# Seven value products and sums of an attention stage move from GpSimd to VectorE

**Profiler page.** How to read it: one execution, slowest core, us unless ns; L and a number is a source line. 1 busy time by engine, 2 the same in 40 slices (tenths; PEclk the granted TensorE clock), 3 DMA queues, 4 the chain that set the end, 5 groups by cost and what they waited for, 6 DMA issues and landing times.

```text
span 692.2 us, 10942 instructions
## 1 busy us (share of the span) xinstructions
PE 554.3 (80%) x3774; PEld 488.6 (71%) x3774; DVE 567.0 (82%) x986; ACT 304.2 (44%) x559; POOL 252.6 (36%) x198
## 2 busy tenths in 40 slices
PE   5879799899979979988997997993254147777994
PEld 5879689788968968988896896883133135555762
DVE  5997986897798698689779869858968999787496
ACT  6664456445546445654654644542020123333332
POOL 4540620350160062025016006205953987375112
PEclk9999999999999999999999999995555658596898
DMA  8910000000000000000000000018000000000001
GB/s 296 303 55 1 1 9 32 0 0 8 30 0 8 30 0 8 30 0 0 8 30 0 8 30 0 8 43 314 0 0 0 1 0 0 1 0 1 1 16 46
DMA packets 10084, 22.80 MB, mean 33 GB/s; under 512 B 1344, under 2 KB 4680, under 8 KB 10064
## 3 DMA queue, kind: packets, MB, share of 16 engines
q1 hardware_dynamic: 10064, 22.55, 9.3%
HBM read 16.91 MB, written 5.64 MB: 33 GB/s over the span
## 4 chain that ended last, share of the span: by engine, by line
PE 50%; DVE 36%; issue 10%; ACT 2%; DMA 1%; SPq 0%; DVEq 0%; ACTq 0%
DVE h_lo L931 5%; DVE state L984 4%; PE pu L295 4%; PE pu L297 4%; PE pu L296 4%; PE pg L295 4%; PE acc L295 4%; DVE qs_lo L375 4%; DVE hidden L946 4%; PE acc L296 3%; PE acc L297 3%; PE pg L297 3%; PE pg L296 3%; PE r L1632 2%; DVE kv L992 2%
## 5 line engine op out<-in xcount | busy, mean ns | idle before, releaser
L485 POOL TENSOR_TENSOR state<-state,qT 128x512 f32<-128x512 f32 x31 | 44.0, 1422 | 308.9 <-DVE state L984 308.9
L946 DVE SCALAR_TENSOR_TENSOR hidden<-hidden,coef,pu 128x512 f32<-128x512 f32 x144 | 106.6, 742 | 46.5 <-PE pu L297 26.3
L751 ACT ACTIVATE hidden<-pg 128x512 f32<-128x512 f32 x144 | 85.1, 596 | 123.7 <-DVE h_lo L931 75.1
L931 DVE TENSOR_TENSOR h_lo<-hidden,h_hi 128x512 fp32r<-128x512 f32 x144 | 119.1, 831 | 0.5
L295 PE MATMUL acc<-h_hi,w_hi 128*128 128x256 f32 x288 | 88.4, 307 | 28.1 <-DVE h_lo L931 27.1
L295 PE MATMUL pg<-x_hi,w_hi 128*128 (+1 forms) x288 | 89.0, 309 | 9.9 <-DVE w_lo L890 9.7
L675 ACT ACTIVATE h_hi<-hidden 128x512 fp32r<-128x512 f32 x130 | 81.2, 625 | 11.2 <-PE acc L297 5.6
L295 PE MATMUL pu<-x_hi,w_hi 128*128 (+1 forms) x288 | 82.4, 286 | 0.5 <-POOL w_lo L476 0.3
L296 PE MATMUL pu<-x_lo,w_hi 128*128 (+1 forms) x288 | 82.1, 285 | 0.0
L297 PE MATMUL pg<-x_hi,w_lo 128*128 (+1 forms) x288 | 82.1, 285 | 0.0
L296 PE MATMUL pg<-x_lo,w_hi 128*128 (+1 forms) x288 | 81.9, 284 | 0.0
(11 more groups left out here) (221 smaller groups left out, 1307.5 us busy)
## 6 DMA issues: line engine op xcount, KB each, us to landing
w_raw<-experts SPq DMA_DIRECT2D x5, 768.0 KB, 6.3
qkvp_scratch<-stage SPq DMA_DIRECT2D x7, 512.0 KB, 2.6
att<-qkvp_scratch SPq DMA_DIRECT2D x2, 1792.0 KB, 10.4
w_raw_third<-experts SPq DMA_DIRECT2D x3, 768.0 KB, 7.0
out<-zf SPq DMA_DIRECT2D x4, 256.0 KB, 2.2
x_sb<-xT SPq DMA_DIRECT2D x1, 896.0 KB, 7.6
x_scratch<-x2n SPq DMA_DIRECT2D x7, 128.0 KB, 1.9
x_all<-x_scratch SPq DMA_DIRECT2D x1, 896.0 KB, 12.4
```

Source lines behind the costliest of these rows:

```text
L485: nc.gpsimd.tensor_tensor(s, s, qT[:, :].unsqueeze(1).broadcast_to((P, 2, T)), ALU.mult).then_inc(qs_done, 1)
L751: nc.scalar.activation(hidden[:, s:s + 2 * T], pg[n % 2][:, :], ACT.Silu).then_inc(silu_done, 1)
L931: vec.tensor_tensor(h_lo[:, s:s + 2 * T], hidden[:, s:s + 2 * T], h_hi[:, s:s + 2 * T].bitcast(F32), ALU.subtract).then_inc(lo_done, 1)
L946: vec.scalar_tensor_tensor(out=hidden[:, s:s + 2 * T], in0=hidden[:, s:s + 2 * T], scalar=coef[:, bass.ds(b * NE + n // 2, 1)], in1=pu[n % ...
```

**Starting point.**

| | before |
|---|---|
| timed executions | 690.34, 687.19, 689.36 us; median 689.36 us |
| profiled execution | span 692.2 us (the page holds no other time of it) |
| VectorE busy, whole span | 567.0 us, 82% |
| TensorE busy, whole span | 554.3 us, 80% |
| GpSimd busy, whole span | 252.6 us, 36% |
| VectorE, TensorE, GpSimd busy between 500 and 692.2 us | 153.46, 124.65, 99.44 us |

**Task.**

```python
def _L0_ffn_ref(x, in_proj_w, in_proj_b, out_w, out_b, ln1_g, ln1_b, router_w, ...):
    T, B, C = x.shape
    D = C // H                                     # 128 channels, 16 heads of 8
    q, k, v = jnp.split(x @ in_proj_w.T + in_proj_b, 3, axis=-1)
    ...
    scores = jnp.einsum('tbhd,sbhd->bhts', q, k) * scale
    attn = jax.nn.softmax(scores, axis=-1)
    ctx = jnp.einsum('bhts,sbhd->tbhd', attn, v).reshape(T, B, C)
    h = _layernorm(x + ctx @ out_w.T + out_b, ln1_g, ln1_b)
    ...                                            # routing: top 2 of 8, the larger index
    return _layernorm(h + moe_out, ln2_g, ln2_b)
x = x + _L0_attn_ref(_L0_cond_ref(x, ...), ...)
x = x + _L0_ffn_ref(_L0_cond2_ref(x, ...), ...)
```

**Change tried.** The lists of the query entries whose value products and sums GpSimd makes are empty. VectorE's loop makes every entry that is not in them, and TensorE's wait for GpSimd's sums falls to zero. GpSimd's order of work is otherwise unchanged: its waits for each group's probabilities stay where they are, with nothing to do behind them.

```diff
-        POOL_VALUES = [[3], [1, 3], [1, 3], [1, 3]]
+        POOL_VALUES = [[], [], [], []]
```

**Predicted.** VectorE was taken to carry the chain in the first two groups, TensorE in the last two. Net 1 us earlier, zero, then about 4 us of stall put the end 2 to 3 us later: 691.5 us, range 685 to 697.5 us.

**Effect.** New time over old: 1.0068, so slower.

The kernel became slower by 0.68%: median 694.58 us of 13 executions (692.43 to 698.39), beside 690.53 us of 13 of the kernel before; the ratio is 1.0068 with a 95% interval of 1.0045 to 1.0091. The forecast was 691.5 us, with 685 to 697.5 us as its range.

What follows compares the result with a forecast made beforehand.

Steps and rivals of the forecast that it cites:

- within 0.5%: Whole kernel: the forecast's case that the time stays within 0.5% of the kernel before, chance 0.42.
- slower by over 0.5%: Whole kernel: the forecast's case that the change makes it slower by over 0.5%, chance 0.38.
- A product and a sum cost 3.3 us, 23 us in all: VectorE, attention stage: seven added products and sums, 1.42 and 1.93 us each; 3.3 us in group one, 6.7 us in each other.
- A norm beside a busy GpSimd loses 5.5 us, and only part of that is returned: VectorE's first norms: 10.7 us beside a busy GpSimd, 5.2 us beside an idle one; remaining score products still collide.
- The first two groups end 1 us earlier: Groups one and two: 3.3 plus 6.7 us added, about 11 us returned by freer norms, net 1 us earlier.
- The third group comes out at zero: Group three: 6.7 us added, some 2 us hidden by TensorE's lead, about the rest returned by a freer norm; net zero.
- In the last group TensorE stands still for about 4 us and nothing comes back: Last group: 6.7 us added against 2.4 us of slack stalls TensorE about 4 us; its norm was already undisturbed.
- The slack that this step starts from: Last group: 2.4 us between the third product and sum's end at 642.4 us and TensorE's turning of the values at 644.8 us.

**Why the forecast came near, and the term that it missed.**

The main cause of the measured 694.6 us: VectorE's seven further products and sums cost 19.6 us (with nobody making them the kernel took 674.9 us), and GpSimd's not making them gives back 15.7 us (that kernel against the 690.65 us of the kernel before), chiefly in three norms that GpSimd no longer interrupts. The 19.6 us hold some 4 us that TensorE loses by its clock, which two waits for VectorE's sums keep at half: from the turning of the values to the next norm the last two groups took 3.6 and 3.9 us with nobody making the seven, and 6.1 and 5.7 us after the change. With TensorE kept busy in the two waits by 34 matmuls that nobody reads, the changed kernel took 690.2 us, the time of the kernel before (ratio 0.9992, 0.9969 to 1.0016).

The forecast was 691.5 us, the kernel before plus 2 to 3 us, with "within 0.5%" as the likeliest case (0.42) ahead of "slower by over 0.5%" (0.38). It became 4.1 us and 0.68%; the interval of 0.45 to 0.91% holds the edge between the two cases, so the noise leaves open which of them came true. The forecast's steps, one by one:

- **A product and a sum cost 3.3 us, 23 us in all.** A little high. That price was a mean over instructions some of which GpSimd held up; undisturbed, a pair follows the next every 3.1 us, which makes 21.5 us. The 19.6 to 20.4 us that reached the end are not all of this work: TensorE's clock is in them too.
- **A norm beside a busy GpSimd loses 5.5 us, and only part of that is returned.** Right. The three norms fell from 10.7, 10.9 and 11.4 to 5.4, 6.9 and 5.2 us, and rose to 8.6, 10.9 and 11.0 us when GpSimd made its products again with no use for them, at 711.0 us.
- **The first two groups end 1 us earlier.** Right in the net: the second norm ended 0.9 us earlier. Both terms were too large, and their errors cancel: the sums lost 8.3 us in place of 10, the norms gave back 9.2 us in place of 11.
- **The third group comes out at zero.** Too low a return. TensorE waited 6.2 us for the sums and the norm began 3.5 us late, but the norm was 6.2 us shorter, and the second group's routing before it was 2.5 us shorter, since TensorE ran it at full clock (1.00 from 590 to 595 us) in place of half (0.50 from 590 to 600 us before). The group's routing ended 3.1 us early.
- **In the last group TensorE stands still for about 4 us and nothing comes back.** The slack that this step starts from was read rightly, though the sum that ends at 642.4 us is VectorE's second of that group and not its third. The wait was 3.7 us, and the turning of the values came 0.9 us late. This term is the step that failed: it held the stand-still alone. TensorE went on at half clock, so the norm came 2.4 us late, and the end 3.9 us. From 3.1 us early to 3.9 us late the last group lost 7.0 us in place of 4. The clock after the waits of the third and fourth group was in no term of the sum; filling those waits gave back 4.4 us.

That the shift was still missed by only 1 to 2 us is in part luck: the third group's return was too low and the last group's loss too low, and the two errors have opposite signs. The rest of the 3.1 us between forecast and result is the base: the forecast went by a median of 689.36 us of three executions, and 13 give 690.53 us.

The clock stands at 0.50 during the 6.2 us wait of the third group and at 0.54 over the 5.8 us behind it, against 1.00 behind the same wait once it was filled, so those are the levels of 1.2 and 2.4 GHz. The Trainium skill, page "TensorE: Matmul & The Clock Gate", section "HAM oscillation — how this bites in real kernels", describes an engine that waits for transfers between bursts: it is throttled in the wait and starts the next burst cold. This trace agrees only in the start behind the wait, at 0.50: the clock had fallen 2 us before the third group's wait began, with TensorE at work, and 8 us before the fourth's.

One thing stays open. In the last group's later experts the clock was at half for some microseconds in the profiles before and after (0.66 from 665 to 670 us before; 0.50 there and 0.86 in the next 5 us after), and not at all in that of the filled kernel. From the beginning of the last norm to the experts' last sum it took 33.3 us before, 34.8 us after, 33.4 us with nobody making the seven, and 31.8 us both with the waits filled and with both engines making them. One profile of each can't say whether the change or the filling does that, so a part of the 4.4 us may lie there.

**What to carry to other kernels.**

Before work is moved from GpSimd to VectorE, price both sides: not only what VectorE will make, but also what its short instructions lose today while GpSimd works (here 15.7 us against 19.6 us). Then look at which waits of TensorE the move makes: one that used to stand in one place and now stands in another costs its length and, where the clock is at half when it begins, a longer stretch at half clock behind it. Where such a wait can't be avoided, spare matmuls in it may pay, as they did here with 4.4 us.

**What the runs showed of the hardware.**

- One VectorE product of 128x4, 0.16 us alone, took 2.26 us beside a GpSimd product of 128x1024 that had begun 0.09 us before it; the two ended within 0.02 us.
- The two costs add almost without interplay: GpSimd's seven products cost the kernel 15.7 us where VectorE doesn't make them and 16.4 us where it does.
- TensorE's granted clock of the changed kernel fell from 1.00 to 0.50 between 599 and 601 us, while TensorE was busy for 0.91 us or more of every microsecond from 592 to 601 us.
- 26 matmuls of 128x512 that nobody reads, in a wait of 6.2 us, hardly held up the turning behind them, which began 0.05 us after VectorE's last sum, and the matmul of the experts after them took 0.48 us instead of 0.78 us.
